# Early loads, projections over seven banks, and second-layer preparation moved into the tile loop

## The edit

The loads of context and rows are split in halves and issued first with the projection weights, and the other loads follow in the order of their use. Only tiles 0 and 1 are projected ahead of the loop, over seven banks, and VectorE instead of ScalarE copies their keys and queries out. Tile 0 gets its norms and scales in thirds. The first steps of tile 0 become an iteration -1 of the loop, which also projects tile 2. The dequantisation, the transposes of the expert weights, the products that join base and adapter weights, the turned weights and the first two key rotations move from in front of or behind the loop into tiles 3 to 7. Two projections of each tile change their place within the tile.

```diff
...
-        rope_banks = lambda n: ((0, 1), (0, 1), (0, 1), (6, 7), (4, 5), (6, 7), (2, 3), (4, 5))[n]
+        rope_banks = lambda n: ((0, 1), (0, 1), (0, 1), (0, 1), (4, 5), (6, 7), (2, 3), (4, 5))[n]
...
+        early = (0, 1, 2, 3, 4, 5, 7)
+        project_bank = lambda t, k: banks[early[(5 * t + k) % 7]] if t < 2 else turn(k)[:, :]
...
-            sp.dma_start(c_rows[:, :, :], c_src).then_inc(ld["ctx"], 16)
+            halves = (slice(0, B // 2), slice(B // 2, B))
+            sp.dma_start(c_rows[:, halves[0], :], c_src[:, halves[0], :]).then_inc(ld["ctx0"], 16)
+            sp.dma_start(x_rows[:, halves[0], :], x_src[:, halves[0], :]).then_inc(ld["x0"], 16)
+            sp.dma_start(wkv_s[:, :], wkv).then_inc(ld["wkv"], 16)
+            sp.dma_start(wq_s[:, :], wq).then_inc(ld["wq"], 16)
+            sp.dma_start(c_rows[:, halves[1], :], c_src[:, halves[1], :]).then_inc(ld["ctx1"], 16)
+            sp.dma_start(x_rows[:, halves[1], :], x_src[:, halves[1], :]).then_inc(ld["x1"], 16)
...
+            def first_scaled(k):
+
+                heads = slice(k * H, (k + 1) * H)
+                pool.wait_ge(summed, count(0, k, 3))
+                nc.gpsimd.tensor_tensor(rn[:, 0, heads], ssq[:, 0, heads], mhalf[:, 0:H], ALU.pow).then_inc(normed, 1)
+                pool.wait_ge(normed, count(0, k, 3))
+                pool.wait_ge(copied, count(0, k, 3))
+                nc.gpsimd.tensor_tensor(
+                    qkn[0][:, k, :].rearrange("p (h d) -> p h d", d=DH0),
+                    raw[:, 0, k, :].rearrange("p (h d) -> p h d", d=DH0),
+                    rn[:, 0, heads].unsqueeze(2).broadcast_to([P, H, DH0]), ALU.mult).then_inc(A.input_ready, 1)
 
...
+            for k in range(3):
+                first_scaled(k)
+            norms(1)
+            scale_qk(1)
...
+            def save_raw(t, k):
+                dve.wait_ge(squared, count(t, k, 3))
+                nc.vector.tensor_copy(raw[:, t, k, :], project_bank(t, (0, 2, 3)[k])).then_inc(copied, 1)
+
+            context_moments(0)
+            latent_moments(0)
+            context_moments(1)
             normalize(0)
             normalize(1)
-            for t in range(3):
-                sum_squares(t, 0)
-                sum_squares(t, 1)
-                if t < 2:
-                    normalize(t + 2)
-                sum_squares(t, 2)
+            latent_moments(1)
+            for t in range(2):
+                for k in range(3):
+                    sum_squares(t, k)
+                    save_raw(t, k)
+                    if t == 0 and k == 1:
+                        normalize(2)
...
+            for t in range(-1, B):
+                if t + 1 < B:
+                    keys(t + 1, 0)
...
+                if t == 2:
+                    second_constants()
+                elif t in (3, 4):
+                    dequantize(t - 3)
...
+                if t == 4:
+                    gate_sigmoid()
+                elif t == 5:
+                    turned_weights()
+                elif t >= 6:
+                    v1_biased(2 * t - 12)
+                    v1_biased(2 * t - 11)
...
+                if t >= 6:
+                    rotation(t - 6)
...
-                rotation(blk)
+                    normalized(4 + n, yn[g].rearrange("p (t d) -> p t d", d=D), rows, 4 * g, 4).then_inc(up_norm, 1)
+                if blk < 2:
+                    rotation(blk + 2)
...
+            def expert_transposes():
+                pe.wait_ge(ld["w1"], 32)
+                pe.wait_ge(v_saved, count(B - 1, 1, 2))
+                pe.wait_ge(copied, count(B - 1, 2, 3))
+                for m in range(8):
+                    last = nc.tensor.transpose(R[m // 4][:, (m % 4) * P:(m % 4 + 1) * P], w1_s[:, m, :], ident)
+                last.then_inc(prep_ps, 1)
+
+            def lora_transposes():
+                pe.wait_ge(ld["lora"], 32)
+                pe.wait_ge(v_saved, count(1, 1, 2))
+                pe.wait_ge(copied, count(0, 2, 3))
+                for l in range(NLIN):
+                    last = nc.tensor.transpose(banks[2 + l // 4][0:RANK, (l % 4) * P:(l % 4 + 1) * P], lb_rows[:, l, :],
+                                               ident)
+                last.then_inc(prep_ps, 1)
+
+            def ffn_products():
+                pe.wait_ge(prep_a, 3)
+                pe.wait_ge(prep_v, 2)
+                for l in range(NLIN):
+                    dst = R[l // 4][:, (l % 4) * P:(l % 4 + 1) * P]
+                    mm(dst, w_deq[:, l, :], ident, start=True, stop=False)
+                    last = mm(dst, la_s[:, l, :], lbT[:, l, :], start=False, stop=True)
+                last.then_inc(prep_ps, 1)
+
+            def context_transposes():
+                pe.wait_ge(prep_a, 4)
+                for b in range(B):
+                    last = nc.tensor.transpose(R[b // 4][:, (b % 4) * P:(b % 4 + 1) * P], c_rows[:, b, :], ident)
+                last.then_inc(ctxT_ps, 1)
...
             def tile0(t):
 
                 more, ahead = t + 1 < B, t + 3 < B
-                shifted_scores0(t, 0)
+                if t >= 0:
+                    shifted_scores0(t, 0)
                 if more:
                     qk_transposes(t + 1, 0)
                 if ahead:
                     project(t + 3, 0)
+                    project(t + 3, 1)
+                elif t == 5:
+                    expert_transposes()
+                elif t == 6:
+                    value_products(0)
+                    value_products(1)
+                else:
+                    value_products(2)
+                    value_products(3)
                 if more:
                     qk_transposes(t + 1, 1)
-                shifted_scores0(t, 1)
-                if ahead:
-                    project(t + 3, 1)
-                if t == 5:
-                    pe.wait_ge(v_saved, count(B - 1, 1, 2))
-                    pe.wait_ge(copied, count(B - 1, 2, 3))
-                    for b in range(B):
-                        last = nc.tensor.transpose(R[b // 4][:, (b % 4) * P:(b % 4 + 1) * P], c_rows[:, b, :], ident)
-                    last.then_inc(ctxT_ps, 1)
-                elif t >= 6:
-                    value_products(2 * t - 12)
+                if t >= 0:
+                    shifted_scores0(t, 1)
                 if more:
                     qk_transposes(t + 1, 2)
-                mix(t, 0)
+                if t == -1:
+                    lora_transposes()
+                elif t == 5:
+                    ffn_products()
+                if t >= 0:
+                    mix(t, 0)
                 if more:
                     scores_for_max(t + 1, 0)
-                mix(t, 1)
+                if t >= 0:
+                    mix(t, 1)
                 if ahead:
                     project(t + 3, 2)
-                elif t >= 6:
-                    value_products(2 * t - 11)
+                    project(t + 3, 3)
                 if more:
                     scores_for_max(t + 1, 1)
                 if t + 4 < B:
                     transposes(t + 4)
-                if ahead:
-                    project(t + 3, 3)
+                if t == 5:
+                    context_transposes()
+                elif t >= 6:
+                    rotation_products(t - 6)
                 if more:
                     max_transpose(t + 1)
-                out_transposes(t)
+                if t >= 0:
+                    out_transposes(t)
                 if ahead:
                     project(t + 3, 4)
-                project_out0(t)
-
-            pe.wait_ge(prep_a, 3)
-            pe.wait_ge(prep_v, 3)
-            for l in range(NLIN):
-                dst = banks[2 + l // 4][:, (l % 4) * P:(l % 4 + 1) * P]
-                mm(dst, w_deq[:, l, :], ident, start=True, stop=False)
-                last = mm(dst, la_s[l // 4][:, l % 4, :], lbT[:, l, :], start=False, stop=True)
-            last.then_inc(prep_ps, 1)
-            for which in range(3):
-                qk_transposes(0, which)
-            scores_for_max(0, 0)
-            scores_for_max(0, 1)
-            max_transpose(0)
-            pe.wait_ge(prep_a, 4)
-            pe.wait_ge(ld["wo"], 16)
-            for t in range(B):
-                tile0(t)
-
-            def up_bias(blk, g):
-
-                mm(banks[2 + g].rearrange("p (t d) -> p t d", d=D), ident,
-                   bc[:, BC_B1 + blk, :].unsqueeze(1).broadcast_to([P, 4, P]), start=True, stop=False)
-
-
-            pe.wait_ge(A.expd, count(B - 1, 1, 2))
-            up_bias(0, 0)
-            up_bias(0, 1)
-            for g in range(2):
-                pe.wait_ge(v1_rdy, 3 + g)
-                for t in range(4 * g, 4 * g + 4):
-                    pe.wait_ge(x_normed, count(t))
-                    last = nc.tensor.transpose(R[g][:, (t % 4) * P:(t % 4 + 1) * P], y_rows[:, t, :], ident)
-                last.then_inc(rowsT_ps, 1)
-            pe.wait_ge(A.y_ready, count(B - 1))
+                if t >= 0:
+                    project_out0(t)
...
```

(143 more changed lines are left out.)

279 lines of the change are left out of this document (118 added, 161 removed).

## What the kernel has to compute

```python
x = x + xattn0(ctx, layernorm(x), mask)   # 8 batches ("tiles") of 128 rows, 8 heads of 64, keys from context and latents
x = x + ffn0(layernorm(x))                # 3 blocks: 4-bit base weights plus low-rank adapter, layernorm, gelu
x = x + xattn1(layernorm(x), ctx, ctx)    # expert 3: weights transposed, queries and keys rotated, two key sets, gated
x = x + ffn1(layernorm(x))                # 4-bit float quantised gate, up and down products, I = 352

def xattn0(c, l, mask):
    c, l = layer_norm(c), layer_norm(l)
    q = l2norm(l @ Wq) * q_scale
    k, v = split(concat([c, l]) @ Wkv)
    k = l2norm(k) * k_scale
    return layer_norm(softmax(where(mask, 8 * q @ k.T, -big)) @ v @ Wo)
```

## The kernel as it stood

| | us |
|---|---|
| median of 3 runs (lowest, highest) | 345.62 (345.03, 349.83) |
| profiled execution, its own time | 344.03 |
| its span | 342.2 |
| TensorE busy | 271.4 (79% of the span) |
| VectorE busy | 209.9 (61%) |
| ScalarE busy | 151.1 (44%) |
| GpSimd busy | 113.2 (33%) |

### One profiled run, no edit

One profiled execution on the slowest core, in us unless ns is written; L12 is line 12 of the kernel. 1 busy time (PEld: TensorE's weight loads), 2 busy tenths in 40 slices (PEclk: granted clock), 3 DMA queues, 4 the chain that ended last, 5 costly groups with the idle time before them and its releaser, 6 DMA issues.

```text
span 342.2 us, 5440 instructions
## 1 busy us (share of the span) xinstructions
PE 271.4 (79%) x1994; PEld 175.6 (51%) x1994; DVE 209.9 (61%) x539; ACT 151.1 (44%) x279; POOL 113.2 (33%) x120
## 2 busy tenths in 40 slices
PE   0278883999999999887778699978499997746955
PEld 0133351767676757566666555452355554325634
DVE  4542603164746665654636567789648788499793
ACT  1137722366665665635231244357545554411221
POOL 4125873008292746562024302240002222251110
PEclk9999975799999999999999899999679999895785
DMA  4950000000000000000000000000000000000001
GB/s 151 255 170 0 1 2 0 0 2 0 2 0 2 0 3 4 0 2 0 2 0 2 1 0 0 2 0 0 1 2 3 2 2 3 0 0 0 16 17 31
DMA packets 9539, 5.79 MB, mean 17 GB/s; under 512 B 2181, under 2 KB 9001, under 8 KB 9513
## 3 DMA queue, kind: packets, MB, share of 16 engines
q1 hardware_dynamic: 8720, 4.30, 4.8%
q10 hardware_dynamic: 793, 1.14, 1.0%
HBM read 4.92 MB, written 0.52 MB: 16 GB/s over the span
## 4 chain that ended last, share of the span: by engine, by line
PE 59%; DVE 22%; ACT 9%; issue 5%; DMA 2%; SPq 1%; POOL 1%; DVEq 0%
PE ring L1313 9%; PE outs L1395 5%; PE scores L1381 5%; PE outs L1339 4%; DVE negmax L874 3%; PE outs L1648 3%; PE scores L1615 3%; ACT k_bf L575 2%; DVE kT L867 2%; ACT pe_room L699 2%; PE scores L1696 2%; PE outs L1408 2%; PE scores L1523 2%; DMA x_rows<-in_x 2%; PE scores L1353 2%
## 5 line engine op out<-in xcount | busy, mean ns | idle before, releaser
L403 POOL TENSOR_TENSOR rn<-ssq,mhalf 128x24 f32<-128x24 f32 x8 | 33.5, 4184 | 38.8 <-DVE ssq L850 38.8
L1313 PE MATMUL ring<-wkv_s,ln_room 128*128 128x512 f32 x64 | 35.9, 653 | 3.3 <-ACT big L530 1.6
L867 DVE TENSOR_SCALAR kT<-outs,kscol 128x512 f32<-128x512 f32 x16 | 12.0, 751 | 39.1 <-PE outs L1339 39.1
L1395 PE MATMUL outs<-big,pe_room 128*128 128x96 f32 x256 | 31.7, 277 | 0.8 <-DVE o_rows L884 0.7
L1395 PEld LDWEIGHTS outs<-big,pe_room 128*128 128x128 f32 x256 | 29.8, 192 | 3.0 <-DVE o_rows L884 2.5
L850 DVE TENSOR_REDUCE ssq<-sq 128x8 f32<-128x512 f32 x24 | 16.3, 678 | 18.5 <-ACT sq L538 18.5
L874 DVE TENSOR_REDUCE negmax<-scores 128x4 bf16<-128x1024 f32 x16 | 19.6, 1224 | 6.8 <-PE scores L1358 5.9
L409 POOL TENSOR_TENSOR qkn<-big,rn 128x1536 f32<-128x1536 f32 x8 | 22.1, 2761 | 3.6 <-PE outs L1339 3.5
L699 ACT ACTIVATE pe_room<-scores 128x1024 f32<-128x1024 f32 x16 | 16.3, 1028 | 14.8 <-PE scores L1615 14.8
L538 ACT ACTIVATE sq<-ring 128x512 f32<-128x512 f32 x24 | 14.2, 593 | 16.0 <-PE ring L1313 13.7
L472 POOL TENSOR_SCALAR vpe<-mv 128x1 f32<-128x1 f32 x8 | 2.1, 265 | 55.8 <-DVE mv L1120 55.8
(11 more groups left out here) (256 smaller groups left out, 632.3 us busy)
## 6 DMA issues: line engine op xcount, KB each, us to landing
cst<-in_consts ACTq DMA_DIRECT2D x1, 518.0 KB, 3.1
c_rows<-in_ctx SPq DMA_DIRECT2D x1, 512.0 KB, 7.0
qkn<-in_w SPq DMA_DIRECT2D x1, 512.0 KB, 7.5
x_rows<-in_x SPq DMA_DIRECT2D x1, 512.0 KB, 6.4
wkv_s<-in_wkv SPq DMA_DIRECT2D x1, 512.0 KB, 4.9
out_rows<-x_rows SPq DMA_DIRECT2D x8, 64.0 KB, 1.6
bc<-in_vecs ACTq DMA_DIRECT2D x1, 384.0 KB, 6.2
qkn<-in_qweights SPq DMA_DIRECT2D x1, 384.0 KB, 6.5
```

The costliest lines, as they stand in the source:

```text
L403: nc.gpsimd.tensor_tensor(rn[:, t, :], ssq[:, t, :], mhalf[:, :], ALU.pow).then_inc(normed, 1)
L867: nc.vector.tensor_scalar(kT0[t % 2][:, :, half * P:(half + 1) * P], XP[:, :].rearrange("p (a n) -> p a n", a=PAIRS), kscol[:, :], None, A ...
L1313: mm(turn(k)[:, :], operand, weights, start=True, stop=True).then_inc(projected, 1)
L1395: last = mm(OUT[:, (h % 4) * VN:(h % 4 + 1) * VN], pe_room[:, at:at + P], v0[:, t, c, h * V0:h * V0 + VN], start=(c == 0), stop=(c == 1))
```

## Forecast, written ahead of the run

Where the change acts most it saw a serial 60 us start, not bound by throughput; the up and down products were TensorE-bound. Sum: 345.6 - 19 + 4 - 3.7 = 327 us, range 319 to 336.

## On the chip

| | before | after |
|---|---|---|
| median, us | 346.50 (4 runs, 345.03 to 349.83) | 361.99 (4 runs, 358.69 to 364.05) |
| span of the profiled execution, us | 342.2 | 356.9 |
| TensorE busy, us (share) | 271.4 (79%) | 278.2 (78%) |
| VectorE busy, us (share) | 209.9 (61%) | 211.0 (59%) |
| ScalarE busy, us (share) | 151.1 (44%) | 147.4 (41%) |

The account below looks back on a forecast made before the run.

Parts of the forecast that it names:

- 19 us gained at the start: Serial start before the tile loop: shorter by about 19 us together, so the loop opens near 41 us instead of 60.4.
- 4 us lost in tiles 5 to 7: Tiles 5 to 7: added transposes, adapter products and two rotations partly fit, but new waits in TensorE's order cost 4 us.
- 3.7 us gained behind the loop: Up and down products lose one rotation, 1.7 us; the vector work behind them loses another, about 2 us.
- 6 for the first projection: Start: halved loads first and no weight preparation ahead bring the first projection from 21.6 to about 15.5 us, gaining 6 us.
- 9 for the third tile: Start: two tiles instead of three projected before tile 0, without waiting for two banks; the third runs in gaps: about 9 us.
- 3 for the adapter products: Start: the adapter products, 3 us, leave it.
- 2 for the clock: Tile 0's first steps: a fuller TensorE should hold its clock, gaining 2 us more.
- The strongest way to no gain: VectorE's six projection copies and context wait open the loop only near 50 us; preparation between tiles 5 and 7 costs 10: 348 us.
- so part fits: Tiles 5 to 7: TensorE was busy 12.7 of 16 us, so part of the added work fits; plus 4 us overall.

## Review

### Why the prediction was wrong

The forecast was 327 us: 19 us gained at the start, 4 us lost in tiles 5 to 7, 3.7 us gained behind the loop. The kernel took 362 us. Two steps failed: the time of tiles 0 to 4 was taken as unchanged, though the change reorders the work in each of them (8.9 us lost), and the added work of tiles 5 to 7 was taken to fit in part into TensorE's free time, at 4 us (23.4 us lost).

**Main cause.** The gain at the start was real, but three pieces of work were put at the wrong places in the engines' lists. The adapter products and the key rotations had to wait there for their two PSUM banks, which ScalarE or VectorE had yet to empty; two projections left the waits that they had filled and delayed what the next maximum needs; and ScalarE copied the output too late. As an engine works through its list in order, all that stood behind waited too, and in tile 5 a stretch of 17 us at half clock followed. With the projections, the output copy and the key rotations put back, the adapter products moved behind the mixes of tile 5, and the rest of the change kept, the kernel took 333.5 us: these placements cost 28.5 us. Alone, putting right the order in a tile, the adapter products and the rotations gave 11.7, 10.8 and 10.2 us.

**Right: the start.** A gain of 19 us with the loop opening near 41 us was forecast; it opened at 41.3 us instead of 60.4 us. Part of that is luck. The terms as they were written (6 for the first projection, 9 for the third tile, 3 for the adapter products, 2 for the clock) make 20 us and not 19, and the first was too large: the first projection was to come at 15.5 us and came at 17.6 us, 4 us earlier than before. VectorE waits 2.9 us for the second half of the context before it normalizes tile 0, and the load of ScalarE's tables, 1.28 us, now stands between the first transposes (15.7 us) and the first projection; before, it ran at 4.9 us for the exponential of the gate, off this path. The Trainium skill ("ScalarE: Activation LUTs", section "What ACT_TABLE_LOAD costs") gives about 1,283 ns for the load itself, and the trace agrees. The rest made up for it: from the first projection to the open loop it took 23.7 us instead of 38.8 us. Two of the three tiles are projected there, and the granted clock did not fall, where before it was at half from 47.4 to 64.5 us. That a fuller TensorE kept it up is not shown, for the adapter products, behind which it had fallen, left the start as well.

**Missing: the order inside a tile.** The forecast had no term at all for tiles 0 to 4, since each does the same work as before. It read the diff as a move of preparation and passed over that the second and the fourth projection of every tile change their places, and that ScalarE copies the transposed output after a projection and no longer before. The period grew from 15.9 to 18.05 us with TensorE busy for 15.8 us in it. Before, each of the two projections filled a wait: one while ScalarE took the exponential, one while VectorE took the second maximum. Moved ahead, it delays the second scores, and the wait it used to fill is empty: the trace shows 1.02 us ahead of the transposed maxima. With everything of this order as before the period was 16.0 to 16.2 us; with only ScalarE's order as before 17.36 us. So 0.7 us per tile is the copy, and the 1.4 us that are left go to the projections.

**The counter-case.** The strongest way to no gain had been put at 348 us: the loop opens only near 50 us for VectorE's extra copies, and the preparation in tiles 5 to 7 costs 10 us. (Its parts give 345 us, 345.6 - 10.4 + 10.) The first half did not happen; the second pointed the right way and was still too small by 13 us.

**Mis-sized: tiles 5 to 7, 4 us forecast, 23.4 us measured.** The step that failed is the one from "TensorE was busy 12.7 of 16 us there" to "so part fits". The free time in a window says how much work would fit if it could stand in the gaps; it says nothing of work that stands where it must wait. The forecast did name new waits in TensorE's order, but gave them and the work together only 4 us. The adapter products stood ahead of the first mix of tile 5 and waited 3.1 us for ScalarE to empty their banks of the expert weights; ScalarE's own list has these behind the copies for the maxima. Moved behind the second mix, all twelve products cost tile 5 about 6 us over the tile before the change (21.1 against 15.3 us) instead of 14.6. The rotation products of tiles 6 and 7 waited 3.3 and 2.8 us for two banks whose values VectorE reads late in its own list, in tile 6 behind its maxima, and held the output transposes back. With them behind the loop, tiles 6 and 7 took 36.4 us instead of 43.2 us.

**Missing: the clock in tile 5.** The forecast expected a fuller TensorE to keep its clock. In tile 5 the granted clock went to half (1.2 GHz) at 140.35 us, 0.6 us after the wait of 3.1 us ended, and stayed there for 17.0 us with TensorE busy throughout; an adapter product took 0.72 us instead of 0.42 and each mix 3.7 us instead of 2.0. That is about 8.5 us of the 14.6 us, an estimate: 17 us of busy time at half the clock is 8.5 us of work. The wait is not the whole cause. With the wait filled by four products of 512 columns the clock still fell, within the adapter products, but for 6.8 us instead of 17; with the adapter products behind the mixes it fell right after them, for 3.4 us. Nor does the wait decide how long the half clock lasts: in the kernel before, the same products stood at 42 to 47 us with no wait over 0.3 us ahead of them, the clock fell right behind them and stayed at half for 17.1 us (47.4 to 64.5 us), with TensorE idle for part of that time; there it made tile 0 1.8 us longer. The Trainium skill ("TensorE: Matmul & The Clock Gate", section "HAM oscillation — how this bites in real kernels") has the clock fall in waits of TensorE between bursts of products. The trace agrees in part only: tile 5 has such a wait of 3.1 us ahead of its fall, but a wait of 3.3 us in tile 6 left the clock full, and the kernel with the wait filled shows a fall without one. What sets the length of the half clock, with TensorE busy, stays open.

**Mis-sized: behind the loop, 3.7 us gained forecast, 1.4 us lost.** The three blocks of the feed-forward layer lost one rotation and 1.3 us (31.9 to 30.6 us). The rotation taken from behind them gave nothing. It had run on VectorE from 228.6 to 231.8 us while TensorE made the products of the next rotation, which began at 229.8 us and which VectorE needs in any case, so it was off the path. With both rotations back behind the loop that part took 150.0 us, against 152.2 us without them, which bears this out. From the start of the moments behind the blocks to the first scores of the second attention it is 21.6 us before and 21.9 us after. The last stretch, with the same work, took 99.7 us instead of 97.3 us at a mean granted clock of 0.77 instead of 0.82; why the clock was lower there was not looked into.

### What to carry to other kernels

Before work is moved into a pipelined loop, ask for each place what the engine would wait for there, and what stands behind it in the same list; a low busy share is not a slot. When a diff reorders operations that do the same work, give the new order a term of its own: compare, in one period of the timeline, which wait each operation used to fill. A product can wait for the room that it writes as well as for what it reads: here the two banks of the adapter and rotation products were the late ones. A change that loses as a whole may hold a good part: here the start alone was worth 19 us, and it paid once the three placements were put right (333.5 us against 347.0 us before).

### What the runs showed of the hardware that was not expected

TensorE's clock fell to half while the engine was busy without a gap, in a row of twelve float32 products of 128 columns: at 143.85 us, in the kernel with four products of 512 columns directly ahead of them. How long it stayed there with the same work behind differed: 17.0 us after a wait of 3.1 us, 6.8 us with the wait filled, and 3.4 us with the products behind both mixes; in the kernel before, 17.1 us behind the same products without such a wait, with other work following. A wait of 3.28 us at the same place of tile 6 left the clock full in the kernel after; in the kernel with the filled wait the clock fell during it, at 171.1 us, and stayed at half for 10.2 us. At half clock the mix took 3.7 us instead of 2.0 us. The granted clock in the windows does not show a slow start: the first two projections of the kernel after, from 17.6 us on, took about 1.8 us each at a shown clock of 1.00, and from 21.2 us on a projection took 0.86 us.
